# A four-layer cross-attention stack on one core: the order of work around a unit's softmax in layer four

**Profiler page.** One profiled execution on the slowest core, in us unless ns is written; L12 is line 12 of the kernel. 1 busy time (PEld: TensorE's weight loads), 2 busy tenths in 40 slices (PEclk: granted clock), 3 DMA queues, 4 the chain that ended last, 5 costly groups with the idle time before them and its releaser, 6 DMA issues.

```text
span 2055.1 us, 38530 instructions
## 1 busy us (share of the span) xinstructions
PE 1855.3 (90%) x15569; PEld 1570.6 (76%) x15569; DVE 1154.2 (56%) x2106; ACT 973.1 (47%) x2551; POOL 776.3 (38%) x819
## 2 busy tenths in 40 slices
PE   6788887898999999999999999999989788878698
PEld 4566665787888888888888888888867566656587
DVE  3444555445555555566665555556443677767543
ACT  4344444343444444444444444444444566756533
POOL 3322232412434425244352433425231576765400
PEclk9999999999999999999999999999999899999899
DMA  3000001101312223121231322223210000000000
GB/s 113 11 7 4 5 7 38 49 1 21 77 37 64 47 45 67 37 63 42 48 61 32 73 41 57 57 47 63 65 47 1 12 1 2 7 7 2 1 21 21
DMA packets 163201, 71.98 MB, mean 35 GB/s; under 512 B 136512, under 2 KB 154576, under 8 KB 163024
## 3 DMA queue, kind: packets, MB, share of 16 engines
q1 hardware_dynamic: 150672, 50.64, 12.2%
q10 hardware_dynamic: 12352, 18.88, 2.9%
HBM read 33.84 MB, written 2.10 MB: 17 GB/s over the span
## 4 chain that ended last, share of the span: by engine, by line
PE 73%; DVE 11%; ACT 7%; issue 3%; POOL 3%; DMA 1%; SPq 0%; DVEq 0%; ACTq 0%; POOLq 0%
PE ps_high L197 40%; PE ps_four L197 8%; PE ps_four L2663 5%; PE ps_four L2651 5%; PE ps_high L2548 2%; POOL l_sm L1588 2%; ACT l_pt L1734 1%; PE ps_high L2442 1%; DVE l_mx L2177 1%; ACT l_prob L1825 1%; PE ps_four L2458 1%; DVE l_sm L2169 1%; DVE l_mx L2182 1%; ACT l_sm L1779 1%; PE ps_high L2477 1%
## 5 line engine op out<-in xcount | busy, mean ns | idle before, releaser
L1835 ACT ACTIVATE l_ao<-ps_four,columns 128x512 fp32r<-128x512 f32 x128 | 88.0, 687 | 387.9 <-PE ps_four L2663 377.3
L1622 POOL TENSOR_TENSOR l_prob<-l_prob,l_mx 128x516 f32<-128x516 f32 x128 | 134.1, 1048 | 309.8 <-DVE l_mx L2210 309.8
L1825 ACT ACTIVATE l_prob<-ps_four,l_mx 128x129 f32<-128x129 f32 x512 | 181.8, 368 | 122.6 <-DVE l_mx L2203 122.5
L197 PE MATMUL ps_high<-l_hT,l_wq 128*128 128x512 f32 x768 | 211.1, 410 | 2.1 <-DVE l_hT L2092 2.1
L197 PEld LDWEIGHTS ps_high<-l_wo,l_ao 128*128 128x128 f32 x1536 | 199.7, 192 | 10.6 <-issue 0.7
L197 PE MATMUL ps_high<-l_wo,l_ao 128*128 128x256 f32 x1536 | 204.6, 283 | 0.0
L197 PE MATMUL ps_high<-l_wv,ctxT 128*128 128x512 f32 x768 | 200.1, 396 | 1.4 <-ACT l_qT L1806 1.4
L197 PE MATMUL ps_high<-ctxT,l_wk 128*128 128x512 f32 x768 | 198.1, 393 | 0.0
L1588 POOL TENSOR_TENSOR l_sm<-l_sm,l_mask 128x1024 f32<-128x1024 f32 x64 | 150.1, 2366 | 108.0 <-DVE l_sm L2169 107.9
L2216 DVE COPY l_planes<-l_prob 128x1024 uint16<-128x1024 uint16 x128 | 88.8, 694 | 148.8 <-POOL l_prob L1622 148.8
L197 PEld LDWEIGHTS ps_high<-ctxT,l_wk 128*128 128x128 f32 x768 | 144.5, 188 | 33.6 <-DVE l_V L2191 0.4
(11 more groups left out here) (295 smaller groups left out, 3803.3 us busy)
## 6 DMA issues: line engine op xcount, KB each, us to landing
l_staging<-in_L_xattn_wv ACTq DMA_DIRECT2D x8, 512.0 KB, 4.0
l_staging<-in_L_xattn_wk ACTq DMA_DIRECT2D x8, 512.0 KB, 4.2
l_staging<-in_L_xattn_wq ACTq DMA_DIRECT2D x8, 512.0 KB, 4.1
l_staging<-in_L_xattn_wo ACTq DMA_DIRECT2D x8, 512.0 KB, 4.0
ctx_tok<-in_ctx SPq DMA_DIRECT2D x8, 256.0 KB, 3.2
x_tok<-in_x SPq DMA_DIRECT2D x4, 512.0 KB, 5.6
l_raw_w<-in_L_xattn_mlp_w SPq DMA_DIRECT2D x2, 1024.0 KB, 6.9
l_planesT<-l_planes SPq DMA_TRANSPOSE x128, 3.1
```

What stands on the lines that cost most here:

```text
L197: ins = e.matmul(out, a, b, start=start and i == 0, stop=stop and i == 2, skip_group_check=not check)
L1622: e.tensor_tensor(pr[:, :, 0:S + 1], pr[:, :, 0:S + 1], mx[:, 3, :].unsqueeze(2).to_broadcast([P, GB, S + 1]), ALU.mult).then_inc(sem("poo ...
L1825: ins = e.activation(pr.t[:, b, 0:S + 1], banks[b // 2].t[:, (b % 2) * (S + 2):(b % 2) * (S + 2) + S + 1], ACT.Exp, bias=mx[:, 1, b:b + 1] ...
L1835: e.activation(ao.t[:, 0, :], bk.t, ACT.Identity, bias=self.cols(f"L2_xattn_bv{at + 1}")[:, hd:hd + 1]).then_inc(sem("act.l2_values"), 1)
```

**Starting point.**

| | us |
|---|---|
| median of 3 executions | 2054.57 (2053.98 to 2059.56) |
| the profiled execution's own time | 2056.83 |
| its span in the trace | 2055.1 |
| TensorE matmul busy | 1855.3 (90%) |
| VectorE busy | 1154.2 (56%) |
| ScalarE busy | 973.1 (47%) |
| GpSimd busy | 776.3 (38%) |

**Reference program.**

```python
def attention(q, k, v, mask):
    scores = jnp.einsum('bhqd,bhkd->bhqk', q, k) / jnp.sqrt(jnp.float32(HD))
    scores = scores * mask - 10000.0 * (1.0 - mask)
    probs = jax.nn.softmax(scores, axis=-1)
    return jnp.einsum('bhqk,bhkd->bhqd', probs, v)
ln_out = layernorm(hidden_states, ln1_s, ln1_b)
qkv = ln_out @ w_qkv + b_qkv
q, k, v = jnp.split(qkv, 3, axis=-1)
ctx = merge_heads(attention(split_heads(q), split_heads(k), split_heads(v), ltor_mask))
x = hidden_states + (ctx @ w_ao + b_ao)
ln_out = layernorm(x, ln2_s, ln2_b)
q = ln_out @ w_q + b_q
k, v = jnp.split(encoder_states @ w_kv + b_kv, 2, axis=-1)
ctx = merge_heads(attention(split_heads(q), split_heads(k), split_heads(v), cross_mask))
x = x + (ctx @ w_co + b_co)
mlp_out = gelu(layernorm(x, ln3_s, ln3_b) @ w1 + b1) @ w2 + b2
return x + mlp_out
```

**Modification.**

`l3_sm` gets a third buffer, and is set up behind `l3_pt`. In iteration n the loop emits the multiplication of unit n (`masked`), then VectorE's maxima and subtraction of unit n-1 (`shifted`, before: of unit n, at the end of the iteration), the scores of unit n+1, the second half of the transposes of unit n-2 (before: of n-1), the first half of those of n-1, ScalarE's subtraction of unit n-1, which becomes a stage of its own (`l3_shift2`), and the product with the values of n-2. The tiles of the following MLP wait for other events, since they lie where the attention's buffers were.

```diff
             pl.slot(mx, "rowmax", n)
             pl.emit("l3_shift", n)
-            pl.free("rowmax", n, by=("act.l3_shift", n))
             if kind == "b" and b == GB - 1:
                 pl.free("mask2", g, by=("dve.l3_shift:b", n))
+
+        def shifted_too(n):
+            pl.emit("l3_shift2", n)
+            pl.free("rowmax", n, by=("act.l3_shift2", n))
...
-        sm, pt = self.ring("l3_sm", 2, [P, 16, S], F32, attention), self.ring("l3_pt", 2, [P, 4, 4 * S], F32, attention)
+        pt, sm = self.ring("l3_pt", 2, [P, 4, 4 * S], F32, attention), self.ring("l3_sm", 3, [P, 16, S], F32, attention)
...
             if n < N:
                 masked(n)
             fill()
+            if 1 <= n <= N:
+                shifted(n - 1)
+            if n + 1 < N:
+                scores(n + 1)
+            if n >= 2:
+                probs(n - 2, 1)
+            fill()
+            if 1 <= n <= N:
+                probs(n - 1, 0)
+                shifted_too(n - 1)
             if n >= 2:
                 while self.units[n - 2][:2] not in ready:
                     next(rest)
                 over_v(n - 2, 0)
                 over_v(n - 2, 1)
             fill()
-            if 1 <= n <= N:
-                probs(n - 1, 0)
-            fill()
-            if 1 <= n <= N:
-                probs(n - 1, 1)
-            if n + 1 < N:
-                scores(n + 1)
-            if n < N:
-                shifted(n)
             fill()
         attention.close()
-        probs_done, over_done = ("full", "probT", N - 1, 3), ("full", "over", "l3", N - 1)
-        self.mlp_tiles("l3e", scope, (probs_done, probs_done, over_done, ("pool.l3_masked", N - 1)))
+        over_done = [("full", "over", "l3", N - 2 + i) for i in range(2)]
+        self.mlp_tiles("l3e", scope, (*over_done, ("full", "probT", N - 1, 3), ("full", "probT", N - 1, 0)))
```

More of the change, by code:

```diff
@@ L1772, in l3_probs, with l3_shift2 @@
             e.activation(pt.t[:, r, :], bk.t, ACT.Exp, scale=float(DH) ** -0.5).then_inc(bk.slot.empty, 1)
-        def l3_shift(n):
+        def l3_shift2(n):
             sm, mx = use["sm", n].t, use["rowmax", n].t
@@ L1779, in l3_shift @@
                 ins = e.activation(sm[:, h, :], sm[:, h, :], ACT.Identity, bias=mx[:, h:h + 1])
-            ins.then_inc(sem("act.l3_shift"), 1)
+            ins.then_inc(sem("act.l3_shift2"), 1)
         def ao(stage, bk, rec, ao, b, place):
@@ L1865, in scalar_program @@
         stages = dict(const=const, l0_qk=l0_qk, l0_project=l0_project, l0_scores=l0_scores, l1_loads=l1_loads, l1_xT=l1_xT, norm_xa=norm_xa,
-                      norm_tr=norm_tr, cols=cols, l1_probs=l1_probs, hid3=hid3, l3_keys=l3_keys, l3_queries=l3_queries, l3_probs=l3_probs, l3_shift=l3_shift, l1_ao=l1_ao, l3_ao=l3_ao,
+                      norm_tr=norm_tr, cols=cols, l1_probs=l1_probs, hid3=hid3, l3_keys=l3_keys, l3_queries=l3_queries, l3_probs=l3_probs, l3_shift2=l3_shift2, l1_ao=l1_ao, l3_ao=l3_ao,
                       l2_q=l2_q, l2_w_load=l2_w_load, m_w_load=m_w_load,
@@ L2583, in l3_probs @@
             sm = use["sm", n].t
-            q.wait_ge(*pl.done("dve.l3_shift:s" if r < 2 else "act.l3_shift", n))
+            q.wait_ge(*pl.done("dve.l3_shift:s" if r < 2 else "act.l3_shift2", n))
             bk = fill("probT", n, r)
```

**Outcome.** New time over old: 0.9959, so close to no change.

The changed kernel takes 2044.63 us (2043.3 to 2048.26, four executions); the kernel before takes 2055.95 us (2053.98 to 2059.56) beside it. The ratio is 0.9959, with a 95% interval of 0.9942 to 0.9976: faster by about 8 us, between 5 and 12. The two medians alone differ by 11.3 us, but the kernel before measured 2053.12 and 2051.57 us beside later runs, 8.5 and 6.9 us above the change. I had forecast 27.

A forecast was written before the change was run, and what follows sets the result against it. The VectorE-GpSimd exchange held the units; afterwards TensorE would bind at 8.4 us a unit. Of 39.8 us of waiting, 27 counted as gained: 2054.6 - 27 = 2027.6 us, predicted as 2027, 2009 to 2048 eight times in ten.

The forecast's parts named there:

- Faster: Whole kernel: the change makes it faster by over 0.3%, chance 0.84; within 0.3% had 0.09.
- VectorE's 39.8 us of waiting for GpSimd would nearly all go: Layer four's attention: with multiplication n ahead of maxima n-1, GpSimd's additions run under the maxima, removing nearly all 39.8 us.
- 27 of the 39.8 us would reach the end, 0.85 us a unit: Layer four's attention, 32 units: 27 us of VectorE's removed waiting counted as gained, giving 2027.6 us.
- 60 us of room: Attention's units: TensorE's floor of 8.4 us against 10.3 us a unit allows 1.9 us x 32 = 60 us.
- TensorE's 22.6 us of waiting for the normalised rows would stay or grow: Attention's side work: TensorE's 22.6 us wait for normalised rows stays, and may grow as units shorten.
- The subtraction would cost 9 us more on VectorE: Attention: subtraction always beside GpSimd, 2.11 us against 1.22 alone; some 0.9 us more in perhaps a third of units.
- The slower side: Attention: later second transposes make ScalarE and TensorE wait on each other, 0.3 us a unit, 2064 us; slower, chance 0.07.

**Why the prediction was right on the direction and wrong on the size.**

I had forecast 27 us, all from the attention's loop, the stretch from the first multiplication by the mask to the last maxima. The kernel gained about 8.

The main cause: the change lets VectorE go through a unit in 5.8 us where it took 8.1, but only where TensorE has little side work (projections and outputs of other groups). The time thus won is spent standing in the stretches that TensorE's side work binds. The loop shortened by 2.1 us of 324.6: 6.4 less between the first and the last multiplication, 4.3 more from there to the last maxima, which the new order emits an iteration later. The number that shows who binds in the long stretches: with 15.1 us of TensorE's side work left out of the changed kernel, the loop got 12.7 us shorter, all of it in the distances of 12 us and more between units. With VectorE's copies of the values moved to later places in its queue instead, it stood 33.7 us less at them and more elsewhere, and the loop got only 1.3 us shorter.

**Faster: right, but in part by luck.** The layout of the buffers, which the prediction didn't count, gives 3.9 us alone (2049.37 against 2053.12 us, ratio 0.9981, between 0.9965 and 0.9996). The changed kernel's ratio is 0.9959, between 0.9942 and 0.9976. So 0.0022 is left for the reordering, about 4.5 us, and the two intervals are too wide to tell that from nothing.

**VectorE's 39.8 us of waiting for GpSimd would nearly all go: right.** 6.5 us are left. With the maxima put back ahead of the multiplication in the changed kernel the wait was 70.2 us and the kernel took 2102.82 us.

**27 of the 39.8 us would reach the end, 0.85 us a unit: the step that failed.** I took a floor for TensorE from its mean share, 82% of 10.3 us, and concluded 60 us of room; of the 12.8 us that I took off the 39.8, the sum names only 9. The loop gained 2.1 us, not 27. A mean share is a floor only if the work can be spread evenly. Here side work comes in bursts. In the eight distances of 12 us and more between units of the changed kernel TensorE is busy 91% and VectorE 49%, and in three of them 96% and 43%; in the 23 shorter ones it is TensorE 75% and VectorE 94%. The shorter distances gave 49.3 us, in which VectorE got ahead, and the long ones took 42.8 of them: VectorE's waits for TensorE's side products went from 30.6 to 68.2 us. Why neither engine gets far enough ahead to carry work from one kind of stretch to the other is argued and not shown: there is one set of four banks for the scores, and the queues run in order, but no run had more banks or spread the side work otherwise. The Trainium skill says under "Optimization Strategy" of "Perfetto Trace Analysis" that the most-contended engine can change over time, and that interleaving the regimes can then pay. The trace agrees with the first half, with TensorE at 91% and 75% in the two kinds of stretch; no run here tried the second.

**TensorE's 22.6 us of waiting for the normalised rows would stay or grow: wrong.** Its weight loads waited 12.2 us for them, its matmuls 10.3 instead of 20.7. TensorE's three main waits for ScalarE shrank together from 43.8 to 19.8 us, 24.0 less, which I hadn't counted, partly because the second transposes come an iteration later: with that undone alone, TensorE waited 26.0 us for ScalarE's subtraction instead of 5.4, and the kernel took 2059.12 us.

**TensorE's new wait: not in the sum at all.** Its scores now stand close behind the multiplication that empties their banks, and its waits for VectorE's multiplication and subtraction rose from 8.8 to 34.5 us, more than the 24.0 that it no longer waited for ScalarE. The place of the scores is still the better one: with them at the end of the iteration the kernel took 2109.4 us.

**The subtraction would cost 9 us more on VectorE: wrong, it cost nothing more.** All 32 took 58.0 us before and 57.4 after. Single ones got longer, up to 3.40 us, others ran alone.

**The slower side, TensorE and ScalarE waiting for each other over the later transposes: didn't happen.** Without that delay the loop was 14.4 us longer.

**What I left out:** the MLP's tiles. The diff swaps the buffers' places so that w2 waits for the last transposes and not for the last product with the values. That alone, in the kernel before, is the 3.9 us told above, about half of the gain of 8; in its profile the time from the last maxima to the end is 122.6 us instead of 126.3. In the change it is 119.1 us. Those further 3.5 us are no second gain: counted from the start of the last multiplication to the end, it is 129.5 us with the layout alone and 130.4 in the change. What comes behind the last maxima also ran at another granted clock of TensorE, 0.95 with the layout alone and 0.99 in the change, where its matmuls took 109.6 and 106.8 us.

Each of three parts of the reordering, undone alone, lengthens the loop: by 14 us the later second transposes, by 54 the multiplication ahead of the maxima, by 60 the early scores. All together they shorten it by 2.1 us against the old order. A part of the two larger figures is TensorE's granted clock, 0.86 over those loops against 0.92, with 12.0 and 19.9 us more of matmul time. The parts aren't separate gains that add up.

**What to carry to other kernels.**

When a wait between two engines is removed, don't hold the other engines' mean busy share against it. Cut the stage at each unit, take the limit of every stretch, and add them up: the gain is counted only where the freed engine binds. Where another is busy nearly all the time the freed one will only stand, as VectorE did here for 12.6 us at a time. And undoing one part of a reordering measures that part within the new order, not what it would earn in the old one. Read a diff's buffer layout too: which event a following stage's tiles wait for can be worth as much as the reordering, as it was here: about 3.9 of 8 us.

**What the runs showed of the hardware.**

VectorE's subtraction and GpSimd's addition can each lengthen the other. Timeline of the changed kernel, GpSimd and then VectorE:

```profile
1786.54 5.68 POOL L1592 TENSOR_TENSOR l_sm<-l_sm,l_mask 128x1024 f32<-128x1024 f32 x2
```

```profile
1786.74 3.23 DVE L2183 TENSOR_TENSOR l_sm<-l_sm,l_mx 128x1024 f32<-128x1024 f32 x1
```

The subtraction, 1.22 us alone, took 3.23 us. The two additions took 5.68 us where they take 4.7 otherwise, and the longest single one is 3.37 us (in the kernel before: 2.41). The difference, 2.0 us, is about what was left of the first addition when the subtraction started, and the second addition, 3.37 us, took 1.0 us more than the median. The multiplication, whose large input is in PSUM, stayed at 1.21 to 1.23 us throughout, and so did the maxima at 1.20 to 1.22. The Trainium skill, in "SBUF — State Buffer" under "Who interferes with whom", says that a VectorE instruction with two SBUF inputs contends with a GpSimd instruction that reads SBUF, for a shared pair of ports which is "an exclusive lock", while one with at most one SBUF input (and outside certain fast modes) doesn't contend; these durations, 3.23 us for the subtraction and 1.21 to 1.23 us for the multiplication, agree with that.
